# Weight sums with more buffers, key blocks ahead of value blocks, two normalized tiles, and an attention-to-FFN seam without a barrier, in a retention-plus-ternary-FFN layer

### What does this kernel compute?

```
scores = (q @ k.T) * SCALE * gamma**|i-j| * causal
y = layernorm(scores @ v) * ln_w + ln_b
x = x + layernorm((y * silu(xn @ wg.T)) @ wo.T)
# FFN
weight_quant(w): s = 1/mean(|w|);  clip(round(w*s), -1, 1)/s
act_quant(x):    s = 128/max(|x|);  clip(round(x*s), -128, 127)/s
mid = silu(bitlinear(x, w_gate)) * bitlinear(x, w_up)
x = x + layernorm(bitlinear(fwht(mid), w_down))
```

### What was edited?

- Sum buffers: six instead of three in the prefix (the three new ones lie in memory that the units use later), eight in the units and gate blocks (the five new ones in the input and normalization buffers). A piece's buffer, its semaphore and its count come from `sum_slot`.
- Group 0 of the prefix runs the key block of tile t beside the value block of tile t-4; six `kp` buffers hold the keys. Slab 1 is loaded when slab 0 has landed, slabs 2 and 3 after a given block; before, all four were issued at once.
- Two buffers `xnb`; in group 0 the normalization and the transposes run ahead of the projection, and VectorE normalizes a tile ahead of the next tile's statistics; so too in group 3.
- The drain and `stage_done` are gone. The scale row `os_s` is stored by passes. The first pass's tokens (`xq0`) and scale row are loaded during the projection, and the first gate/up weights when the last tile's projection blocks end. The last tile's quantization and transposes run inside the FFN's first blocks. The tokens of passes 1 to 3 use one buffer `xq1`.

```diff
+    LAG = 4
+    for t0 in range(NT + LAG):
+        if t0 < NT:
+            ORDER.append(("k", 0, t0))
+        if t0 >= LAG:
+            ORDER.append(("v", 0, t0 - LAG))
+    for g0 in range(1, NG):
+        for t0 in range(NT):
+            ORDER += [("k", g0, t0), ("v", g0, t0)]
...
-        xnb = sbt("xnb", [128, D], BF16)
+        xnb = [sbt("xnb0", [128, D], BF16)]
...
-        kp = [sbt("kp%d" % i, [128, 512], BF16) for i in range(2)]
+        kp = [sbt("kp%d" % i, [128, 512], BF16) for i in range(6)]
         vp = [sbt("vp%d" % i, [128, 512], BF16) for i in range(2)]
+        ms_pre = mst + [sbt("msp%d" % i, [128, 1024]) for i in range(3)]
+        xnb.append(sbt("xnb1", [128, D], BF16))
+
+        cursor = xt_at
+        ms_own = mst + [sbt("mso%d" % i, [128, 1024]) for i in range(5)]
...
+        def sum_slot(i):
+
+            if i < SUM_U0:
+                return ms_pre[i % 6], ms_pin[i % 6], i // 6 + 1
+            j = i - SUM_U0
+            return ms_own[j % 8], ms_oin[j % 8], j // 8 + 1
...
             def load_sum(i):
+                back = 6 if i < SUM_U0 else 8
...
-                if i >= 3:
-                    if (i - 3) % 2 == 0:
-                        sync.wait_ge(ms_dve, (i - 3) // 2 + 1)
+                if i >= back and not SUM_U0 <= i < SUM_U0 + 8:
+                    if (i - back) % 2 == 0:
+                        sync.wait_ge(ms_dve, (i - back) // 2 + 1)
                     else:
-                        sync.wait_ge(ms_act, (i - 3) // 2 + 1)
...
-            sync.drain().then_inc(stage_done, 1)
-            sync.wait_ge(stage_done, NENG)
+
 
             for j in range(IC):
                 if j >= NSTG:
                     sync.wait_ge(tn_rdy, j - NSTG + 1)
+                else:
+                    sync.wait_ge(o_done, 4 * (NT - 1) + j + 1)
                 sync.dma_start(out=stg[j % NSTG][:, :], in_=wgu[j]).then_inc(stg_in[j % NSTG], 16)
...
+            pool.wait_ge(x_in[0], 16)
             load_slab(0)
-            load_slab(1)
...
+            pool.wait_ge(slab_in[0], 16)
+            load_slab(1)
+            pool.wait_ge(blk_done, b_k(0, 10))
+            load_slab(2)
+            pool.wait_ge(blk_done, b_v(0, 9))
+            load_slab(3)
...
+                if t == NT - 2:
+
+                    pool.wait_ge(yg_rdy, NT)
+                    pool.wait_ge(xq_st, 16)
+                    pool.dma_start(out=xq0[:, :], in_=xq_s[0]).then_inc(xq_in, 16)
+                    pool.wait_ge(os_st, 16)
+                    pool.dma_start(out=SBG[:, :], in_=os_s[0:1, 0:G].broadcast_to([128, G])).then_inc(sbg_in, 16)
...
-                if i > 0:
-                    vector.wait_ge(tr_rdy, 2 * i)
-                vector.tensor_scalar(out=xnb[:, :], in0=xt[p][:, :], scalar1=c_(CO_LMV + 2 * p),
+                if i > 1:
+                    vector.wait_ge(tr_rdy, 2 * (i - 1))
+                vector.tensor_scalar(out=xnb[p][:, :], in0=xt[p][:, :], scalar1=c_(CO_LMV + 2 * p),
                                      scalar2=c_(CO_RSTD + p), op0=ALU.subtract, op1=ALU.mult).then_inc(xn_rdy, 1)
...
-            for g in range(NG):
+            ln_norm(1)
+            ln_stats(2)
+            for t in range(NT + LAG):
+                if t + 2 < NT:
+                    ln_norm(t + 2)
+                if t + 3 < NT:
+                    ln_stats(t + 3)
+                if t >= LAG:
+                    v_prefix(0, t - LAG)
+            for g in range(1, NG):
                 for t in range(NT):
-                    if g == 0:
-                        if t + 2 < NT:
-                            ln_stats(t + 2)
-                        if t + 1 < NT:
-                            ln_norm(t + 1)
                     if g == 2 and t == NT - 1:
                         ln_stats(NT)
                     if g == 3:
+                        ln_norm(NT + t)
                         if t + 1 < NT:
                             ln_stats(NT + t + 1)
-                        ln_norm(NT + t)
                     v_prefix(g, t)
...
+            for t in range(NT + LAG):
+                if t + 1 < NT:
+                    ln_transpose(t + 1)
+                if t < NT:
+                    pe.wait_ge(tr_out, 2 * (t + 1))
+                    block_(b_k(0, t), t)
+                if t >= LAG:
+                    block_(b_v(0, t - LAG), t - LAG)
+                if t > LAG:
+                    state(0, t - LAG - 1)
```

More of the change, by code:

```diff
@@ L109, in build_program, with b_k, b_v @@
              + [("wg", g) for g in range(NG)] + [("wo", g) for g in range(NG)])
-    def b_pref(g, t):
-        return 2 * (g * NT + t)
+    LAG = 4
+    ORDER = []
+    for t0 in range(NT + LAG):
[6 more added lines that the diff above has]
+            ORDER += [("k", g0, t0), ("v", g0, t0)]
+    PLACE = {key: i for i, key in enumerate(ORDER)}
+    def b_k(g, t):
+        return PLACE["k", g, t]
+    def b_v(g, t):
+        return PLACE["v", g, t]
     B_OWN = 2 * NG * NT
@@ L125, in on_dve @@
         if b < B_OWN:
-            return b % 2 == 1
+            return ORDER[b][0] == "v"
         return b < B_G and (b - B_OWN) % 12 >= 8
@@ L135, in slab_of @@
         if b < B_OWN:
-            return 2 * (b // 2 // NT) + b % 2
+            return 2 * ORDER[b][1] + (ORDER[b][0] == "v")
         if b < B_G:
@@ L219, in build_program @@
         slab = [sbt("slab%d" % i, [128, FC * 512], BF16) for i in range(4)]
+        xt_at = cursor
         xt = [sbt("xt%d" % i, [128, D]) for i in range(2)]
-        xnb = sbt("xnb", [128, D], BF16)
+        xnb = [sbt("xnb0", [128, D], BF16)]
         S = sbt("S", [128, HEADS * 128])
@@ L238, in build_program @@
         att_end = cursor
-        cursor = qkv_at + 8192
-        kp = [sbt("kp%d" % i, [128, 512], BF16) for i in range(2)]
+        cursor = qkv_at
+        kp = [sbt("kp%d" % i, [128, 512], BF16) for i in range(6)]
         vp = [sbt("vp%d" % i, [128, 512], BF16) for i in range(2)]
+        ms_pre = mst + [sbt("msp%d" % i, [128, 1024]) for i in range(3)]
+        xnb.append(sbt("xnb1", [128, D], BF16))
+        cursor = xt_at
+        ms_own = mst + [sbt("mso%d" % i, [128, 1024]) for i in range(5)]
         cursor = ms_at
@@ L253, in build_program @@
         gt = [sbt("gt%d" % i, [128, D], BF16) for i in range(2)]
+        cursor = qkv_at + 24576
         xqb = [sbt("xqb0", [128, D], BF16)]
@@ L279, in build_program @@
         cursor = over + 17 * 8192
[L280 to L284, removed]
+        xq1 = sbt("xq1", [128, FC * G], BF16)
         ring = [sbt("ring%d" % i, [128, 4096], F8) for i in range(NRING)]
-        xq1_at = cursor
+        dn_at = cursor
         dn = sbt("dn", [128, GT * D], BF16)
         after_dn = cursor
-        cursor = xq1_at
-        xq1 = sbt("xq1", [128, FC * G], BF16)
+        cursor = dn_at
+        xq0 = sbt("xq0", [128, FC * G], BF16)
+        cursor = dn_at
+        tds = [sbt("tds%d" % i, [128, 1024]) for i in range(4)]
+        cursor = dn_at
+        tdsi = [sbt("tdsi%d" % i, [128, 1024], I32) for i in range(4)]
         cursor = after_dn
@@ L377, in build_program @@
         y_st = [sem("y_st%d" % i) for i in range(3)]
-        ms_in = [sem("ms_in%d" % i) for i in range(3)]
+        ms_pin = [sem("ms_pin%d" % i) for i in range(6)]
+        ms_oin = [sem("ms_oin%d" % i) for i in range(8)]
         ms_dve = sem("ms_dve")
@@ L409, in build_program @@
         xq_st = sem("xq_st")
+        os_st = sem("os_st")
         td_in = [sem("td_in%d" % i) for i in range(4)]
@@ L456, in store_xq @@
             pool.dma_start(out=xq_s[s], in_=xqT[:, :]).then_inc(xq_st, 16)
+            pool.wait_ge(qs_rdy, GT * (s + 1))
+            pool.dma_start(out=os_s[0:1, s * G:(s + 1) * G].rearrange("o (t p) -> p (o t)", p=128),
+                           in_=cols[:, CO_OS + s * GT:CO_OS + (s + 1) * GT],
+                           allow_slow_non_contiguous=True).then_inc(os_st, 16)
         block = es.enter_context(nc.Block())
@@ L472, in load_sum @@
             def load_sum(i):
+                back = 6 if i < SUM_U0 else 8
                 if i == 0:
                     sync.wait_ge(const_rdy, 1)
-                if i >= 3:
-                    if (i - 3) % 2 == 0:
-                        sync.wait_ge(ms_dve, (i - 3) // 2 + 1)
-                    else:
-                        sync.wait_ge(ms_act, (i - 3) // 2 + 1)
-                sync.dma_start(out=mst[i % 3][:, :], in_=sum_src(i)).then_inc(ms_in[i % 3], 16)
+                if i == SUM_U0:
+                    sync.wait_ge(ms_dve, SUM_U0 // 2)
+                    sync.wait_ge(ms_act, SUM_U0 // 2)
+                if i == SUM_U0 + 3:
+                    sync.wait_ge(xn_rdy, 2 * NT)
+                    sync.wait_ge(tr_rdy, 4 * NT)
+                if i >= back and not SUM_U0 <= i < SUM_U0 + 8:
+                    if (i - back) % 2 == 0:
+                        sync.wait_ge(ms_dve, (i - back) // 2 + 1)
+                    else:
+                        sync.wait_ge(ms_act, (i - back) // 2 + 1)
```

(149 more changed lines are left out.)

5 lines of the change are left out of this document (removed).

### What does the profiler show before the change?

How to read it: one execution, slowest core, us unless ns; L and a number is a source line. 1 busy time by engine, 2 the same in 40 slices (tenths; PEclk the granted TensorE clock), 3 DMA queues, 4 the chain that set the end, 5 groups by cost and what they waited for, 6 DMA issues and landing times.

```text
span 5150.4 us, 61457 instructions; the slowest of 8 cores (5128.5 to 5150.4 us)
## 1 busy us (share of the span) xinstructions
PE 4519.2 (88%) x22290; PEld 2098.5 (41%) x22290; DVE 2406.7 (47%) x2972; ACT 1417.8 (28%) x2137; POOL 353.9 (7%) x597
## 2 busy tenths in 40 slices
PE   4888898988989688489899989878999989999998
PEld 2334444544444344233334434333444434444443
DVE  3323433434432288445567538773344553436411
ACT  1222222333333244255564434001111001110001
POOL 0000000000001100000122222000000000000000
PEclk8999999999989899699999999989999999999999
DMA  6588347577678844399997787223222232222352
GB/s 139 136 215 222 109 125 182 172 184 180 176 184 230 234 153 174 105 320 325 324 332 225 242 227 232 100 70 120 75 74 89 74 115 90 74 74 74 85 167 86
DMA packets 180295, 838.70 MB, mean 163 GB/s; under 512 B 23072, under 2 KB 23072, under 8 KB 158752
## 3 DMA queue, kind: packets, MB, share of 16 engines
q1 hardware_dynamic: 123696, 576.77, 36.8%
q0 software_dynamic: 56304, 258.00, 18.9%
HBM read 784.34 MB, written 109.07 MB: 173 GB/s over the span
## 4 chain that ended last, share of the span: by engine, by line
PE 54%; DMA 27%; DVE 11%; issue 4%; ACT 2%; POOL 0%; DVEq 0%; POOLq 0%; SPq 0%; ACTq 0%
PE PA L1453 16%; PE PA L1650 10%; PE PA L1654 9%; DMA tgu_s<-ring 9%; PE PA L1681 8%; DMA mst<-wgu 6%; PE PB L1681 4%; DMA td_s<-tdo 4%; DMA mst<-wd 2%; PE PT L1681 2%; PE PS L1681 2%; DMA xt<-x_own 2%; DVE cols L761 1%; DMA xt<-x_pref 1%; DMA out<-x2h 1%
## 5 line engine op out<-in xcount | busy, mean ns | idle before, releaser
L1650 PE MATMUL PA<-xq,ring 128*128 128x512 bf16 x4096 | 942.7, 384 | 115.6 <-DVE ring L1131 110.3
L1453 PE MATMUL PA<-slab,X 128*128 128x512 bf16 x4096 | 938.0, 388 | 40.7 <-ACT kp L1215 26.5
L1654 PE MATMUL PA<-xq,ring 128*128 128x512 bf16 x4096 | 925.8, 379 | 0.0
L1650 PEld LDWEIGHTS PA<-xq,ring 128*128 128x128 fp8e4 x4096 | 399.4, 99 | 621.4 <-issue 163.3
L1453 PEld LDWEIGHTS PA<-slab,X 128*128 128x128 bf16 x4096 | 402.9, 100 | 518.5 <-issue 85.6
L1654 PEld LDWEIGHTS PA<-xq,ring 128*128 128x128 fp8e4 x4096 | 400.8, 98 | 483.3
L1681 PE MATMUL PA<-ring,reg 128*128 128x512 fp8e4 x2048 | 449.2, 382 | 15.6 <-DMA ring<-td_s 13.4
L1453 PE MATMUL PA<-X,slab 128*128 128x512 bf16 x2048 | 457.5, 381 | 0.0
L795 DVE TENSOR_REDUCE acols<-mst 128x1 f32<-128x1024 f32 x192 | 231.1, 1213 | 425.2 <-DMA mst<-wgu 224.1
L1157 DVE TENSOR_TENSOR sg<-PA,SBG 128x512 f32<-128x512 f32 x256 | 176.3, 689 | 383.8 <-PE PA L1650 383.4
L1166 DVE TENSOR_TENSOR hb<-sg,PA 128x512 bf16<-128x512 f32 x256 | 175.6, 686 | 353.9 <-PE PB L1621 205.7
(11 more groups left out here) (185 smaller groups left out, 3722.1 us busy)
## 6 DMA issues: line engine op xcount, KB each, us to landing
mst<-wgu SPq DMA_DIRECT2D x256, 512.0 KB, 5.6
stg<-wgu SPq DMA_DIRECT2D x64, 2048.0 KB, 24.3
ring<-tgu_s SPq DMA_DIRECT2D x192, 512.0 KB, 3.4
mst<-wd SPq DMA_DIRECT2D x128, 512.0 KB, 5.8
tds<-wd POOLq DMA_DIRECT2D x128, 512.0 KB, 6.5
ring<-td_s SPq DMA_DIRECT2D x128, 512.0 KB, 3.5
xt<-x_own SPq DMA_DIRECT2D x32, 1024.0 KB, 5.0
tgu_s<-ring POOLq DMA_DIRECT2D x64, 512.0 KB, 15.7
```

The source lines that it names most:

```text
L1453: m = pe.matmul(out=bank[b % 3], lhsT=lhsT, rhs=rhs, start=(k == 0), stop=(k == FC - 1), skip_group_check=True)
L1650: m = pe.matmul(out=psg, lhsT=wt[:, k * 128:(k + 1) * 128], rhs=xs[:, k * G:(k + 1) * G], start=(k == 0), stop=(k == FC - 1), skip_group_c ...
L1654: m = pe.matmul(out=psu, lhsT=wt[:, D + k * 128:D + (k + 1) * 128], rhs=xs[:, k * G:(k + 1) * G], start=(k == 0), stop=(k == FC - 1), skip ...
```

### What were the times without the change?

| | |
|---|---|
| median of 3 runs | 5302.55 us (5151.57 to 5465.32) |
| the profiled execution | 5151.95 us; span 5150.4 us on its slowest core |
| PE busy | 4519.2 us, 88% of the span |
| DVE, ACT, POOL busy | 2406.7, 1417.8, 353.9 us |
| DMA | 838.70 MB, mean 163 GB/s |

### What happened to the run time?

The edit saved 4.5% of the run time.

| | before | after |
|---|---|---|
| profiled execution | 5151.95 us | 4915.04 us |
| span of the slowest core | 5150.4 us | 4913.5 us |
| median of 6 runs | 5383.93 us | 4933.34 us |
| ratio | | 0.9553, 95% interval 0.9516 to 0.9591 |

The change made the kernel 4.5% faster; the two profiled executions lie 237 us apart, where 184 us were forecast. The medians also hold executions in which one die ran at a lower clock; the four others of the changed kernel took 4915.04, 4918.72, 4919.62 and 4947.07 us, so the ratio and the profiled executions are the numbers to use, and some 15 us between two executions say little.

What follows compares the result with a forecast made beforehand. TensorE, busy 88% of the span, was taken as the bound: its work plus its gaps. Savings of 75, 47 and 62 us, together 184 us from 5152 us, gave about 4968 us, 8 in 10 between 4880 and 5060.

Steps and rivals of the forecast that it cites:

- The three mechanisms that were named: Three kinds of TensorE gap the change was to shorten: normalization 75 us, sums 47 us, seam 62 us.
- the term for the sums: TensorE's 92.1 us of waits for ktm, behind late sum pieces while slabs load: more buffers save half, 47 us.
- normalization: TensorE's 122.4 us of waits for the normalized tile: two buffers and the new order break the tile-to-tile chain, saving 75 us.
- the seam: Projection to FFN: scale row's transfers and first weights move under the projection, 16 us stays; 62 us saved.
- The rival that was named: Where slabs and sums meet, DMA lacks slack; late slabs replace sum waits, leaving some 5085 us; within 2% given 0.09.

### Why the prediction had the direction right and the size too small

Forecast were 4968 us, 184 us less than the profiled execution of before; it measured 4915 us, 237 us less, and the ratio's interval (4.1 to 4.8% faster) leaves the forecast 3.6% out. The range of 4880 to 5060 us held the profiled time. The three mechanisms that were named are the ones that paid, but each of their sizes was off. Stage by stage, the 53 us that were missing are 35 us in groups 1 and 2 and the units (the term for the sums), 9 us in groups 0 and 3 (normalization) and 22 us in the gate blocks and later FFN passes, which were put at nothing; the seam with the first pass gave 13 us less than forecast.

**Main cause.** Three things made the kernel faster, shown by undoing each alone in the changed kernel: taking the next tile's statistics ahead of the normalization again cost 104 us (5019.21 against 4915.04 us), going back to three sum buffers cost 92 us (5006.74 us), putting the barrier back cost 51 us (4966.43 us). They come to 247 us against the 237 us to be explained, but they are not shares of it. The first two overlap: each alone brings back a long wait for the first tile of group 3 (16.3 and 14.3 us). And they leave some of the gain open: three buffers returned only 7 of the 20 us that groups 1 and 2 had won. The keys four tiles ahead and the staggered slabs were not undone alone, so what they gave is not known.

**Normalization: forecast 75 us; its two stages gave 84.** The prediction took TensorE's wait of 122.4 us for the normalized tile and left 47 us of it as first loads and late slabs. After the change 29.3 us were left, 23.4 of them the wait for the first input, so somewhat more went than was counted. With the old order back, the same two stages took 78 us longer, three quarters of the 104 us that this cost. The mechanism was named rightly (the next tile's input is loaded before its statistics start), but the prediction credited it to two buffers and the new order together. That step was wrong about the buffers: with one normalized tile and the new order the kernel took 4929.23 us and group 3 139 us, as with two; with two tiles and the old order group 3 took 171 us. The loop did not run through the normalized tile. It ran through VectorE's program order: the statistics of tile t+1 stood ahead of the normalization of tile t, and waited for a load (4.91 us) that the normalization before had only just released.

**Sums: forecast 47 us, measured 92. This is the step that failed.** The prediction halved the one row that names the wait in the units (ktm, 92.1 us), on the ground that the bytes stay the same and slabs would be late in turn. In that row the half was about right: 42.0 us were left. What failed is taking that row for all that the buffers touch. With three buffers put back alone, 54 of the 92 us lie in the units on the slowest core: the wait for ktm rises from 32.1 to 77.0 us, and the granted clock falls from 0.98 to 0.95. Another 11 us lie in group 3, whose first tile comes late, 7 us in groups 1 and 2, and 20 us in later stages, unexplained. In groups 1 and 2 TensorE waits for ScalarE's eviction of the keys (kp), a row that the prediction did not count (us in total, times, longest; before, after, and with three buffers):

```profile
PE PA L1453 <- ACT kp L1215: 25.4, 3, 11.5
...
PE PA L1534 <- ACT kp L1280: 10.5, 1, 10.5
...
PE PA L1525 <- ACT kp L1271: 13.9, 2, 9.6
```

Most of that wait went by another part of the change than the buffers; no run shows by which. Nor were slabs late: in the units TensorE's wait for ktm fell, and no wait for a slab took its place (before, after):

```profile
PE PT L1525 <- ACT ktm L1287: 86.6, 10, 18.2
...
PE PT L1611 <- ACT ktm L1361: 32.1, 6, 8.4
```

The DMA was busy 0.67 of the units before and 0.68 after; the burst was short, and a store of finished pieces carries the engines over it. A run with eight buffers and at most three loads under way kept the gain (units 770 us, wait for ktm 27.4 us), so it is the lead that pays, not more loads at once. The rows of the issues (issue, count, KB, median us to landing) show the pieces of the changed kernel while slabs load, 716 to 770 us, and in a quiet stretch, 640 to 700 us:

```profile
mso<-wgu SPq DMA_DIRECT2D x8, 512.0 KB, 35.4
slab<-wv_s POOLq DMA_DIRECT2D x1, 2048.0 KB, 21.3
slab<-wq_s POOLq DMA_DIRECT2D x1, 2048.0 KB, 23.6
```

```profile
mso<-wgu SPq DMA_DIRECT2D x11, 512.0 KB, 5.7
```

Part of the 35.4 us is pieces that wait for each other, since up to eight were under way. With at most three under way, the six pieces issued while the slabs loaded (711 to 759 us) took 8.0 to 40.7 us. In the kernel before, the chain of waits holds pieces of 20.88 and 14.33 us at such a burst (817 and 839 us), and there the engines with their three buffers ran dry; with eight they run dry later. The Trainium skill ("DMA: Bandwidth & Descriptors", section "Issuing engines are not separate DMA queues") says that transfers started by different engines end up on the same 16 DMA engines and interleave. The traces agree: with at most three pieces under way, a piece issued by SyncE took up to 40.7 us while GpSimd's slabs loaded, against a median of 5.5 us in the quiet stretch.

**Seam: forecast 62 us, measured 51** by putting the barrier back (49 by the stages: 57 us in the seam, less 8 in the first pass). Two things were off, in the same direction. The prediction moved the scale row's load under the projection and left 16 us of seam; it took 30. The row was issued behind the tokens only 8 us before the last projection matmul ended (1945 us), and it landed after 34.98 us, not the 23.13 us of before, at 1971.85 us:

```profile
1936.87 34.98 DMA SBG<-os_s
...
1972.89 2.30 DVE ring L1191
```

And the first pass took back part of the earlier start, more than the 5 us that were allowed for (83 us of seam, less 16, counted as 62): with the barrier back it was 11 us shorter by the medians over the cores. Issuing the scale row a tile earlier brought the seam to 17 us, close to the estimate, and the pass swallowed it: 539 instead of 530 us, 4922.87 us in all. The DMA is busy 0.97 of that pass, so its end would come earlier only with its traffic; that is argued, since no run started the traffic earlier.

**The rival that was named** (slabs late instead of sums, about 5085 us; with the prediction's own 62 us for the seam it would be 5090) did not happen: the sums kept their gain.

### What carries over to other kernels?

When an engine works through a fixed program order, look in the chain of waits for an instruction that waits for a load which an instruction behind it, or just before it, releases; moving one line can be worth more than another buffer. Buffers that stretch a lead over a burst of other traffic pay when the DMA has idle time outside the burst, so read the DMA share over the whole stage, not within the burst. A late piece can show in several rows of waits, so look for all that stand behind it before sizing what more buffers give; here the one row that was taken held about half. Time that is won in front of a stage bound by DMA counts only as far as that stage's first transfers start earlier: here, of 13 us won in the seam, 9 us were lost in the pass.

### What did the runs show of the hardware?

A gap costs somewhat more than its idle time. In group 3 of the kernel before TensorE was busy 135.87 us (838 matmuls) at a granted clock of 0.94, and 130.11 us (830 matmuls) at 0.98 in the changed kernel with the barrier put back, which has the new order:

```profile
417.00:555.00 138.00, 130.11 (x830) 68.03 (x827) 77.98 (x141) 41.86 (x66) 1.30 (x3) 0.98 0.51 149
```

For the same 832 matmuls that is 135.7 against 130.6 us, some 5 us on top of the idle time, and the prediction counted idle time alone. About half of it belongs to matmuls that started at the lower of TensorE's two clock levels, 1.2 GHz: a 128x512 matmul took 613 ns there and 379 ns at 2.4 GHz. The clock did not fall with the short gap of every tile. It fell in the wait of 14.8 us at the start of the group, and between the short gaps, some 2 us in each tile's 10 us, it was full but for two dips. Two stretches of the kernel before, behind the long wait and among the short gaps:

```profile
510.00:520.00 10.00, 3.02 (x23) 2.49 (x24) 5.55 (x10) 2.52 (x4) 0.00 (x0) 0.50 0.52 132
...
530.00:540.00 10.00, 8.28 (x54) 4.23 (x53) 4.95 (x9) 2.65 (x4) 0.00 (x0) 1.00 0.34 113
```

The Trainium skill ("TensorE: Matmul & The Clock Gate", section "HAM oscillation — how this bites in real kernels") describes waits for data between matmuls that make the next ones start at the lower clock; the rows of this case agree for the long wait, and the short gaps did not do it at every tile.

The other surprise is the price of small rows: the scale row of 512 values, spread to 128 partitions, took 23.13 us before the change and 34.98 us after it (on the eight cores 23 to 28 us and 29 to 35 us). Both times it was issued right behind the tokens and beside the first weights, so no run shows what it takes alone.
